# Row layout and load order of the down weights, and v kept in memory by chunks of 1024 columns

## The chip, the cores and the metric

One Trainium2 chip (trn2), all 8 cores running the same program on different data: core c takes sequences 2c and 2c+1 of 16. The metric is the device time of one execution in microseconds, set by the slowest core.

## The reference, cut to what matters

For each of 16 sequences of 2048 tokens and 1024 features, one layer is computed: a layer norm, an attention with 16 heads of 64 columns, and beside it a gated feed-forward part whose weights are int32.

```
xn = layernorm(x)
q, k, v = xn @ Wq.T, xn @ Wk.T, xn @ Wv.T            # 16 heads of 64 columns
out_t   = softmax over the own and the previous block of 64 tokens, times v
w       = block weights from the full causal softmax, decayed and scanned over 32 blocks
kv      = einsum(w, k, v);  out_lin = q @ kv
s       = (mix(out_t, out_lin)) @ Wc.T
h       = silu(xn @ w_gate.T / 127) * (xn @ w_up.T / 127)     # 3072 columns
g       = silu(h @ w_down.T / 127)
out     = x + s * g
```

## The kernel before, in words

Each core works on two sequences, one after the other (b = 0 and 1). A sequence has three stages. In the first, tokens are normalized and transposed, and q, k and v are projected; each result goes to memory (qD, qtD, kD, ktD, vD) in tiles. In the second, the main stage, heads and feed-forward work are woven together; in the third the output is projected and written. Two barriers (line 368) of all engines stand around the main stage.

**v.** The projection of v makes 16 tiles v_st of 128 tokens by 1024 columns. SP stores each (lines 552 to 556) into vD[b], which is kept by pairs of heads: [8 pairs, 128 token rows, 16 chunks x 128 columns]. One tile is thus written as 8 x 128 pieces of 256 bytes. In the main stage `sp_qt` (line 762) issues, for each even head i, the loads of the pair: kt, v, and the shifted copy vsh in two halves (lines 776 to 780). Each partition reads one run of 4 KB. v and kt have two buffers; they are first used one head later (line 1639 for TensorE, line 1337 for VectorE).

**The main stage.** Its order is written out by hand: 17 rounds i of NT = 144 ticks, and in each tick one feed-forward matmul (`pe_ffn`, line 1677) and the attention steps that a table gives for it. Feed-forward index f = 144 i + tick - 54. 576 indices are a block of 512 tokens: 24 gate/up units of 16 matmuls ("gu", hidden columns u), then 192 down matmuls ("dn", 8 output tiles u of 24 matmuls). All five engines' programs are made from the same tick loop, so a DMA's place in a queue is the tick at which its line stands, behind all that its engine has waited for.

**Gate/up weights.** `wgu` has NWG = 4 buffers. In the first block of the first sequence the int32 weights are loaded by POOL with a cast to bf16 (`pool_gu`, line 432, 1 MB read and 512 KB written for each unit). The load of unit u waits until TensorE has consumed unit u - 4 and until SP has stored unit u - 4 in bf16 to scr_gu (`sp_cast`, line 733; semaphores cs). POOL issues three at the stage's start and then unit u + 3 in the middle of unit u (line 464). From the second block on, SP loads the bf16 copies (`sp_gu`, line 782), unit u + 3 at the start of unit u, one load of 512 KB each.

**Down weights.** `wd` has one buffer for one half dh of the 1024 output columns, in four quarters q of 6 x 512 columns. `pool_wd` (line 440) loads a quarter with a cast; the first half is loaded in the whole at the start of the main stage, behind the first three units (line 459), and the second half in the down phase, each quarter when it is free (line 466). `sp_wds` (line 744) stores a quarter in bf16 into scr_wd; for dh = 0 this stands behind the scr_gu stores of units 4 to 7 (line 739), for dh = 1 at the start of down tiles 4 to 7. Later blocks load from scr_wd (`sp_wd`, line 799). TensorE waits for a quarter at the first matmul that needs it (line 1710).

```
self.pool_gu(g, u)            # u = 0, 1, 2
self.pool_wd(g, 0, range(4))  # b == 0, ahead of the tick loop
```

Queues: POOL's DMAs run on the queue q0 (software_dynamic), SP's on q1, ACT's on q10; all three run on the same 16 DMA engines.

Of the kernel before, what the change touches and what calls it, by code (L numbers as in the profile page):

```python
# [7 lines left out]
BF16 = mybir.dt.bfloat16  # L8
I32 = mybir.dt.int32
# [13 lines left out]
NHC = 24  # L23
# [167 lines left out]
class K:  # L191
# [18 lines left out]
    def _declare_io(self):  # L210
        nc = self.nc
        t = lambda n, s, d, k: nc.dram_tensor(n, s, d, kind=k).ap()
        ei = "ExternalInput"
        self.x = t("x", [NB, L, D], F32, ei)
        self.wqkT = t("wqkT", [8, 128, 2 * D], F32, ei)
        self.wvT = t("wvT", [128, 8 * D], F32, ei)
        self.wcT = t("wcT", [128, 8, D], F32, ei)
        self.wguT = t("wguT", [NHC, 128, 2048], I32, ei)
        self.wdT = t("wdT", [NHC, 128, D], I32, ei)
        self.tm_col = t("tm_col", [128, 1], F32, ei)  # L220
        self.tm_row = t("tm_row", [128, SEG], F32, ei)
        self.idec_c = t("idec_c", [128, H], F32, ei)
        self.idec_r = t("idec_r", [128, H * SEG], F32, ei)
        self.mdec_r = t("mdec_r", [128, H], F32, ei)
        self.c_id = t("c_id", [128, 128], BF16, ei)
        self.c_half = t("c_half", [128, 7], F32, ei)
        self.c_qm = t("c_qm", [64, L], BF16, ei)
        self.c_km = t("c_km", [64, L], BF16, ei)
        self.c_tri = t("c_tri", [128, SEG], BF16, ei)
        self.c_neg = t("c_neg", [128, SEG], BF16, ei)  # L230
        self.c_pw = t("c_pw", [128, 128], F32, ei)
        self.c_bd = t("c_bd", [128, 128], F32, ei)
        self.out = t("out", [NB, L, D], F32, "ExternalOutput")
        i = "Internal"
        self.scr_gu = t("scr_gu", [NHC, 128, 2048], BF16, i)
        self.scr_wd = t("scr_wd", [2, 128, NHC, 512], BF16, i)
        self.scr_qk = t("scr_qk", [8, 128, 2 * D], BF16, i)
        self.scr_v = t("scr_v", [128, 8 * D], BF16, i)
        self.xnD = t("xnD", [NB, 4, 128, 8 * 512], BF16, i)
        self.qD = t("qD", [NB, 8, 128, L], BF16, i)  # L240
        self.qtD = t("qtD", [NB, 8, 128, L], BF16, i)
        self.kD = t("kD", [NB, 8, 128, L], BF16, i)
        self.ktD = t("ktD", [NB, 8, 128, NCH * 128], BF16, i)
        self.vD = t("vD", [NB, 8, 128, NCH * 128], BF16, i)
        self.yD = t("yD", [NB, 8, 128, L], BF16, i)
        self.gD = t("gD", [NB, L, D], BF16, i)

# [192 lines left out]
    def pool_wd(self, g, dh, quarters):  # L440

        s = self.sem
        for q in quarters:
            if dh == 1:
                if q < 3:
                    g.wait_ge(s["wf"], q + 1)
                else:
                    g.wait_ge(s["dn"], 4)
                g.wait_ge(s["cd%d" % q], 16)
            g.dma_start(out=self.wd[:, 3072 * q:3072 * q + 3072].rearrange("p (u m) -> p u m", u=6),  # L450
                        in_=self.wdT[6 * q:6 * q + 6, :, 512 * dh:512 * dh + 512].rearrange("u p m -> p u m")
                        ).then_inc(s["pd%d" % q], 16)

    def pool_main(self, g, b):
        s = self.sem
        if b == 0:
            for u in range(NWG - 1):
                self.pool_gu(g, u)
            self.pool_wd(g, 0, range(4))
        for i in range(17):  # L460
            for tick in range(NT):
                f = NT * i + tick - OFF
                kind, u, k = self.ffn_at(f)
                if b == 0 and kind == "gu" and k == 8 and u + NWG - 1 < NHC:
                    self.pool_gu(g, u + NWG - 1)
                if b == 0 and kind == "dn" and u == 3 and k % 6 == 5:
                    self.pool_wd(g, 1, (k // 6,))
                kind, u, k = self.ffn_at(f - LAG_G)
                if kind == "dn" and k == 23:
                    self.pool_g(g, b, u)  # L470
                if tick in YE_AT:
                    back, jp = YE_AT[tick]
                    if 0 <= i - back < 16:
                        self.pool_y(g, b, b * H + i - back, jp)
                if i == 16 and tick == 60:
                    g.wait_ge(s["pcs"], 4 * H * (b + 1))
                    g.dma_start(out=self.wc_sb.rearrange("p (c m) -> p c m", c=8),
                                in_=self.wcT).then_inc(s["wc"], 16)
# [38 lines left out]
    def sp_program(self, sy):  # L517
        s = self.sem
# [4 lines left out]
        for b in range(NB):  # L523
# [27 lines left out]
                sy.dma_start(out=self.scr_v, in_=self.wv_sb).then_inc(s["wst"], 16)  # L551
            for lc in range(NCH):
                sy.wait_ge(s["ve"], b * NCH + lc + 1)
                sy.dma_start(out=self.vD[b].rearrange("g p (c m) -> p g c m", c=NCH)[:, :, lc, :],
                             in_=self.v_st[lc % 3].rearrange("p (g m) -> p g m", g=8)
                             ).then_inc(s["sv%d" % (lc % 3)], 16)
                if lc == 1:
                    self.sp_kt(sy, b, 15)
                if lc == 3:
                    if b > 0:  # L560
                        for k in range(4):
                            sy.wait_ge(s["fo%d" % k], 64 * b)
                    for t in range(2):
                        sy.dma_start(out=self.qd[t][64:128, :], in_=self.c_qm).then_inc(s["qkm"], 16)
                        sy.dma_start(out=self.kd[t][64:128, :], in_=self.c_km).then_inc(s["qkm"], 16)
                    sy.wait_ge(s["sq0"], 48 * (8 * b + 5))
                    self.sp_heads(sy, b, 0)
# [165 lines left out]
    def sp_cast(self, sy, kind, u, k):  # L733

        s = self.sem
        if kind == "gu" and k == 15 and u < NHC:
            sy.wait_ge(s["lc%d" % (u % NWG)], 16 * (u // NWG + 1))
            sy.dma_start(out=self.scr_gu[u], in_=self.wgu[u % NWG]).then_inc(s["cs%d" % (u % NWG)], 16)
            if 4 <= u < 8:
                self.sp_wds(sy, u - 4, 0)  # L740
        if kind == "dn" and k == 0 and 4 <= u < 8:
            self.sp_wds(sy, u - 4, 1)

    def sp_wds(self, sy, q, dh):
        s = self.sem
        sy.wait_ge(s["pd%d" % q], 16 * (dh + 1))
        sy.dma_start(out=self.scr_wd[dh, :, 6 * q:6 * q + 6, :],
                     in_=self.wd[:, 3072 * q:3072 * q + 3072].rearrange("p (u m) -> p u m", u=6)
                     ).then_inc(s["cd%d" % q], 16)

    def sp_heads(self, sy, b, i):

# [9 lines left out]
    def sp_qt(self, sy, b, i):  # L762

        s = self.sem
        n = b * H + i
        j = i % 2
        p, r0 = i // 2, 64 * (i % 2)
        if i >= 2:
            sy.wait_ge(s["y"], 2 * (n - 1))
        for half in range(2):  # L770
            sy.dma_start(out=self.qtd[j][64 * half:64 * half + 64, :],
                         in_=self.qtD[b, p, r0:r0 + 64, :]).then_inc(s["lt%d" % j], 16)
        if i % 2 == 0:
            if i >= 4:
                sy.wait_ge(s["y"], 2 * (n - 2))
            sy.dma_start(out=self.kt[p % 2], in_=self.ktD[b, p]).then_inc(s["lk%d" % (p % 2)], 16)
            sy.dma_start(out=self.v[p % 2], in_=self.vD[b, p]).then_inc(s["lk%d" % (p % 2)], 16)
            sy.dma_start(out=self.vsh[p % 2][0:64, :], in_=self.vD[b, p][0:64, :]).then_inc(s["lk%d" % (p % 2)], 16)
            sy.dma_start(out=self.vsh[p % 2][64:128, 128:L],
                         in_=self.vD[b, p][64:128, 0:L - 128]).then_inc(s["lk%d" % (p % 2)], 16)  # L780

    def sp_gu(self, sy, b, u):
        s = self.sem
# [15 lines left out]
    def sp_wd(self, sy, b, blk, dh, quarters):  # L799

        s = self.sem
        B = 4 * b + blk
        for q in quarters:
            if dh == 0:
                if blk > 0 and q == 0:
                    sy.wait_ge(s["dn"], 8 * B)
            elif q < 3:
                sy.wait_ge(s["wf"], 3 * B + q + 1)
            else:
                sy.wait_ge(s["dn"], 8 * B + 4)  # L810
            if B == 1 and dh == 0:
                sy.wait_ge(s["cd%d" % q], 32)
            sy.dma_start(out=self.wd[:, 3072 * q:3072 * q + 3072].rearrange("p (u m) -> p u m", u=6),
                         in_=self.scr_wd[dh, :, 6 * q:6 * q + 6, :]).then_inc(s["wd%d" % q], 16)


    def act_program(self, a):
# [953 lines left out]
```

## Time and profile before

| what | us |
|---|---|
| median of 3 runs | 2333.81 (2331.13 to 2338.83) |
| the profiled execution | 2331.21 |
| its span, slowest core (core 2) | 2329.7 |
| spans of the 8 cores | 2305.5 to 2329.7 |
| TensorE busy (matmuls) | 2113.5 (91%) |
| VectorE busy | 1648.0 (71%) |
| ScalarE busy | 1277.0 (55%) |
| POOL busy | 205.7 (9%) |
| data moved by DMA | 400.79 MB, 172 GB/s on average |

The profile is one execution as seen by core 2. On this core the first main stage lasts from 238 to about 1180 us and the second starts at 1413 us. "Share" of DMA is the time that packets took over that of 16 engines; it can pass 1 a little. The granted clock of TensorE is near 0.96 on all cores.

### The profile page before, as it was taken

The page shows a single profiled execution, that of the slowest core. Times are in us where ns is not written, and L with a number is a line of the kernel's source. Part 1 is how long each engine was busy: PE and PEld are TensorE (multiplying, and loading weights), DVE is VectorE, ACT ScalarE, POOL GpSimd, SP SyncE. Part 2 cuts the span into 40 slices and gives each one's busy share as a digit, 9 for nine tenths or more (in the row PEclk, how much of TensorE's full clock was granted, in tenths as well). Part 3 has the DMA queues.
Part 4 walks back from the last instruction along what each step waited for, and adds up shares of the span by engine and source line. Part 5 has one row for each costly group of instructions (what it writes and reads, how often), then busy time and mean ns, then how long its engine had stood idle before and what let it go on. Part 6 is the DMA issues. An engine that isn't in the chain of part 4 may idle for free.

```text
span 2329.7 us, 60101 instructions; the slowest of 8 cores (2305.5 to 2329.7 us)
## 1 busy us (share of the span) xinstructions
PE 2113.5 (91%) x21120; PEld 1107.7 (48%) x21120; DVE 1648.0 (71%) x3367; ACT 1277.0 (55%) x3171; POOL 205.7 (9%) x273
## 2 busy tenths in 40 slices
PE   3899488999999999999668997999999999999976
PEld 2444144445555555555324443555555555555542
DVE  5433367879989988997434304998998899899832
ACT  2324356657767766775103235776676777677610
POOL 1000101100000000001230000001000000100024
PEclk9999689999999999999789998999999999999988
DMA  8896999674555545444997446454544553544298
GB/s 207 204 253 165 191 225 223 144 229 120 147 144 173 150 116 185 119 115 143 239 301 262 172 129 220 124 151 128 174 150 125 184 149 114 173 143 126 85 228 252
DMA packets 167332, 400.79 MB, mean 172 GB/s; under 512 B 51840, under 2 KB 74624, under 8 KB 165376
## 3 DMA queue, kind: packets, MB, share of 16 engines
q1 hardware_dynamic: 140560, 323.53, 46.2%
q0 software_dynamic: 18480, 46.15, 10.9%
q10 hardware_dynamic: 8000, 27.27, 3.6%
q8 instruction: 177, 2.90, 0.5%
q14 instruction: 115, 0.94, 0.1%
HBM read 317.18 MB, written 109.05 MB: 183 GB/s over the span
## 4 chain that ended last, share of the span: by engine, by line
PE 77%; DMA 13%; DVE 4%; issue 2%; SPq 1%; ACT 1%; POOL 0%; DVEq 0%; POOLq 0%; ACTq 0%
PE ps_xy L1697 25%; PE ps_xy L1715 14%; PE ps_s L1579 7%; PE ps_s L1469 5%; PE ps_pm L1646 5%; PE ps_s L1484 3%; DMA pool<-wguT 3%; PE ps_pm L1608 3%; PE ps_xy L1469 3%; DMA pool<-yD 2%; DMA pool<-x 2%; PE ps_xy L1484 2%; PE ps_s L1435 2%; DMA kD<-pool 2%; PE ps_pm L1618 1%
## 5 line engine op out<-in xcount | busy, mean ns | idle before, releaser
L1697 PE MATMUL ps_xy<-pool 128*128 128x512 bf16 x3072 | 782.3, 383 | 41.5 <-DMA pool<-wguT 39.2
L1239 DVE TENSOR_REDUCE nm<-ps_s 128x1 f32<-128x1024 f32 (+5 forms) x544 | 528.3, 977 | 109.8 <-PE ps_s L1579 107.0
L980 ACT ACTIVATE pool<-ps_s,nm 128x1024 bf16<-128x1024 f32 (+5 forms) x544 | 498.6, 920 | 60.5 <-DVE nm L1239 58.1
L1697 PEld LDWEIGHTS ps_xy<-pool 128*128 128x128 bf16 x3072 | 284.4, 98 | 345.0 <-issue 72.5
L1715 PE MATMUL ps_xy<-pool 128*128 128x512 bf16 x1536 | 386.4, 380 | 13.2 <-DMA pool<-wdT 9.8
L1343 DVE TENSOR_TENSOR pool<-pool 128x1024 bf16<-128x1024 bf16 (+7 forms) x768 | 364.6, 529 | 20.9 <-ACT pool L1011 10.7
L1579 PE MATMUL ps_s<-pool 128*128 128x512 bf16 (+3 forms) x992 | 276.8, 353 | 19.1 <-ACT pool L980 10.8
L1715 PEld LDWEIGHTS ps_xy<-pool 128*128 128x128 bf16 x1536 | 142.1, 98 | 164.8 <-issue 25.3
L1037 ACT ACTIVATE pool<-ps_xy 128x512 f32<-128x512 f32 x192 | 114.8, 598 | 176.5 <-PE ps_xy L1697 175.8
L1646 PEld LDWEIGHTS ps_pm<-pool 128*128 128x128 bf16 x4352 | 168.3, 99 | 73.5 <-issue 13.6
L965 ACT ACTIVATE pool<-ps_s,nm 128x128 bf16<-128x128 f32 x512 | 180.2, 378 | 31.6 <-PE ps_pm L1608 23.6
L1646 PE MATMUL ps_pm<-pool 128*128 128x64 bf16 x4352 | 177.5, 194 | 6.9 <-DVE pool L1343 3.2
L1469 PE MATMUL ps_s<-pool 128*128 128x512 bf16 x688 | 159.8, 389 | 22.1 <-DVE pool L1165 13.7
L487 POOL DMA_DIRECT2D yD<-pool x128 | 67.5, 531 | 1179.3 <-ACT pool L1027 1179.3
L1357 DVE SCALAR_TENSOR_TENSOR pool<-pool,ps_xy 128x512 f32<-128x512 f32 x192 | 131.2, 683 | 48.5 <-ACT pool L1037 43.1
L1579 PEld LDWEIGHTS ps_s<-pool 128*128 128x128 bf16 x992 | 88.7, 98 | 113.3 <-issue 46.9
L1367 DVE TENSOR_TENSOR pool<-pool,ps_xy 128x512 bf16<-128x512 f32 x192 | 131.0, 682 | 14.2 <-PE ps_xy L1697 12.3
L1233 DVE TENSOR_REDUCE nm<-ps_s 128x8 f32<-128x1024 f32 x64 | 78.2, 1222 | 67.9 <-PE ps_s L1569 67.6
L1469 PEld LDWEIGHTS ps_s<-pool 128*128 128x128 bf16 x688 | 67.5, 100 | 103.9 <-issue 32.1
L965 ACT ACTIVATION_READ_ACCUMULATOR pool<-ps_s,nm 128x1 f32 x512 | 111.3, 217 | 0.0
L1435 PE MATMUL ps_s<-pool 128*128 128x512 bf16 x352 | 85.3, 403 | 28.5 <-DMA pool<-yD 28.4
L980 ACT ACTIVATION_READ_ACCUMULATOR pool<-ps_s,nm 128x1 f32 x544 | 110.5, 203 | 0.0
(119 smaller groups left out, 2414.7 us busy)
## 6 DMA issues: line engine op xcount, KB each, us to landing
pool<-scr_gu SPq DMA_DIRECT2D x168, 512.0 KB, 3.8
pool<-scr_wd SPq DMA_DIRECT2D x56, 768.0 KB, 6.2
pool<-qtD SPq DMA_DIRECT2D x64, 256.0 KB, 5.7
pool<-x SPq DMA_DIRECT2D x64, 256.0 KB, 9.1
out<-pool ACTq DMA_DIRECT2D x64, 256.0 KB, 7.4
pool<-wguT POOLq DMA_DIRECT2D x24, 512.0 KB, 10.5
scr_gu<-pool SPq DMA_DIRECT2D x24, 512.0 KB, 10.8
pool<-x ACTq DMA_DIRECT2D x20, 512.0 KB, 9.8
```

The lines of the kernel that those rows point to most:

```text
L965: inst = a.activation(out=self.Ew[:, 128 * j:128 * j + 128], in_=self.ring[sl][:, 128 * kk:128 * kk + 128], func=AF.Exp, bias=self.nm[hp][ ...
L980: a.activation(out=self.E[:, e0:e0 + w], in_=self.ring[sl][:, 0:w], func=AF.Exp, bias=self.nm[hp][:, j:j + 1], accum_out=self.acc[hp][:, j ...
L1239: ch.did(v.tensor_reduce(out=self.nm[n % 2][:, j:j + 1], in_=self.ring[sl][:, 0:w], axis=AXX, op=ALU.max, negate=True), s["mx"], NPC * n + ...
L1343: ch.did(v.tensor_tensor(out=self.kwb[n % NKB][:, (lo - 16 * jp) * 64:1024] .rearrange("p (r e t) -> p r e t", e=32, t=2), in0=w.unsqueeze ...
L1357: ch.did(v.scalar_tensor_tensor(out=self.ag, in0=self.th[U % 2], scalar=1.0, in1=self.ps_x, op0=ALU.add, op1=ALU.mult), s["a"], 2 * U + 1)
L1367: ch.did(v.tensor_tensor(out=self.h[:, 512 * (u % NHC):512 * (u % NHC) + 512], in0=self.ag, in1=self.ps_y, op=ALU.mult), s["a"], 2 * U + 2)
L1435: mm = t.matmul(self.out_unit(lc)[:, 512 * oh:512 * oh + 512], self.yf[q % 2][:, 512 * jc + 128 * (lc % 4):512 * jc + 128 * (lc % 4) + 128 ...
L1469: mm = t.matmul(ps[:, 512 * k:512 * k + 512], self.wqk_sb[p][:, D * j + 128 * dc:D * j + 128 * dc + 128], self.xn[:, c0:c0 + 512], start=d ...
L1579: mm = t.matmul(ps[:, 512 * k:512 * k + e], self.qd[n % 2][:, 128 * c:128 * c + 128], self.kd[n % 2][:, m0 + 512 * k:m0 + 512 * k + e], st ...
L1646: mm = t.matmul(self.ps_m[:, 64 * j0:64 * j0 + 64], self.kwb[n % NKB][:, 128 * j0:128 * j0 + 128], v, start=M == 0 and j0 == 0, stop=M == ...
L1697: mm = t.matmul(self.ps_x if part == 0 else self.ps_y, self.wgu[U % NWG][:, 1024 * part + 128 * dc:1024 * part + 128 * dc + 128], self.xb[ ...
L1715: mm = t.matmul(self.ps_x if o % 2 == 0 else self.ps_y, self.h[:, 512 * k + 128 * tc:512 * k + 128 * tc + 128], self.wd[:, 512 * k:512 * k ...
```

## The change

Three things are changed. The int32 down weights are laid out by the host as [2 halves, 4 quarters, 128 partitions, 3072], so that a quarter is one run of 12 KB per partition in place of six runs of 2 KB; scr_wd has the same layout in bf16. The loads of the first half move from the start of the main stage into the tick loop, one quarter in the middle of units 8, 11, 14 and 17, each behind the load of unit u + 3; their stores move from behind the scr_gu stores of units 4 to 7 to those of units 16, 18, 20 and 22. And vD becomes [128 token rows, 16 chunks, 1024 columns]: a tile of v is stored as 128 runs of 2 KB, and the pair loads read runs of 256 bytes, 16 (or 15) per partition.

```diff
-        self.wdT = t("wdT", [NHC, 128, D], I32, ei)
+        self.wdT = t("wdT", [2, 4, 128, 3072], I32, ei)
-        self.scr_wd = t("scr_wd", [2, 128, NHC, 512], BF16, i)
+        self.scr_wd = t("scr_wd", [2, 4, 128, 3072], BF16, i)
-        self.vD = t("vD", [NB, 8, 128, NCH * 128], BF16, i)
+        self.vD = t("vD", [NB, 128, NCH, D], BF16, i)
...
-            g.dma_start(out=self.wd[:, 3072 * q:3072 * q + 3072].rearrange("p (u m) -> p u m", u=6),
-                        in_=self.wdT[6 * q:6 * q + 6, :, 512 * dh:512 * dh + 512].rearrange("u p m -> p u m")
-                        ).then_inc(s["pd%d" % q], 16)
+            g.dma_start(out=self.wd[:, 3072 * q:3072 * q + 3072], in_=self.wdT[dh, q]).then_inc(s["pd%d" % q], 16)
...
-            self.pool_wd(g, 0, range(4))
...
                 if b == 0 and kind == "gu" and k == 8 and u + NWG - 1 < NHC:
                     self.pool_gu(g, u + NWG - 1)
+                if b == 0 and kind == "gu" and k == 8 and u in (8, 11, 14, 17):
+                    self.pool_wd(g, 0, ((u - 8) // 3,))
...
-                sy.dma_start(out=self.vD[b].rearrange("g p (c m) -> p g c m", c=NCH)[:, :, lc, :],
-                             in_=self.v_st[lc % 3].rearrange("p (g m) -> p g m", g=8)
-                             ).then_inc(s["sv%d" % (lc % 3)], 16)
+                sy.dma_start(out=self.vD[b][:, lc, :], in_=self.v_st[lc % 3]).then_inc(s["sv%d" % (lc % 3)], 16)
...
-            if 4 <= u < 8:
-                self.sp_wds(sy, u - 4, 0)
+            if u >= 16 and u % 2 == 0:
+                self.sp_wds(sy, (u - 16) // 2, 0)
...
-        sy.dma_start(out=self.scr_wd[dh, :, 6 * q:6 * q + 6, :],
-                     in_=self.wd[:, 3072 * q:3072 * q + 3072].rearrange("p (u m) -> p u m", u=6)
-                     ).then_inc(s["cd%d" % q], 16)
+        sy.dma_start(out=self.scr_wd[dh, q], in_=self.wd[:, 3072 * q:3072 * q + 3072]).then_inc(s["cd%d" % q], 16)
...
-            sy.dma_start(out=self.v[p % 2], in_=self.vD[b, p]).then_inc(s["lk%d" % (p % 2)], 16)
-            sy.dma_start(out=self.vsh[p % 2][0:64, :], in_=self.vD[b, p][0:64, :]).then_inc(s["lk%d" % (p % 2)], 16)
-            sy.dma_start(out=self.vsh[p % 2][64:128, 128:L],
-                         in_=self.vD[b, p][64:128, 0:L - 128]).then_inc(s["lk%d" % (p % 2)], 16)
+            v = self.vD[b][:, :, 128 * p:128 * p + 128]
+            sh = self.vsh[p % 2].rearrange("p (c m) -> p c m", c=NCH)
+            sy.dma_start(out=self.v[p % 2].rearrange("p (c m) -> p c m", c=NCH), in_=v).then_inc(s["lk%d" % (p % 2)], 16)
+            sy.dma_start(out=sh[0:64], in_=v[0:64]).then_inc(s["lk%d" % (p % 2)], 16)
+            sy.dma_start(out=sh[64:128, 1:NCH], in_=v[64:128, 0:NCH - 1]).then_inc(s["lk%d" % (p % 2)], 16)
...
-            sy.dma_start(out=self.wd[:, 3072 * q:3072 * q + 3072].rearrange("p (u m) -> p u m", u=6),
-                         in_=self.scr_wd[dh, :, 6 * q:6 * q + 6, :]).then_inc(s["wd%d" % q], 16)
+            sy.dma_start(out=self.wd[:, 3072 * q:3072 * q + 3072], in_=self.scr_wd[dh, q]).then_inc(s["wd%d" % q], 16)
...
-    wd = np.asarray(L0_ffn_w_down).reshape(D, NHC, 128).transpose(1, 2, 0)
+    wd = np.asarray(L0_ffn_w_down).reshape(2, 512, 4, 6, 128).transpose(0, 2, 4, 3, 1).reshape(2, 4, 128, 3072)
```

## Rows read from the trace of the kernel before

**Rows 1.** The page's busy line of TensorE, and who waited for whom on TensorE.
```profile
PE 2113.5 (91%) x21120; PEld 1107.7 (48%) x21120; DVE 1648.0 (71%) x3367; ACT 1277.0 (55%) x3171; POOL 205.7 (9%) x273
...
PE ps_xy L1697 <- DMA pool<-wguT: 39.2, 3, 23.7
```

**Rows 2.** Timeline of TensorE: start, us, line, operation, [idle before, releaser].
```profile
252.18 3.14 PE L1697 MATMUL ps_xy<-pool 128*128 128x512 bf16 x7
...
265.99 1.89 PE L1697 MATMUL ps_xy<-pool 128*128 128x512 bf16 x8
291.56 4.46 PE L1697 MATMUL ps_xy<-pool 128*128 128x512 bf16 x12 [23.67 <-DMA pool<-wguT]
...
334.41 3.14 PE L1697 MATMUL ps_xy<-pool 128*128 128x512 bf16 x7 [7.79 <-DMA pool<-wguT]
...
394.75 2.98 PE L1697 MATMUL ps_xy<-pool 128*128 128x512 bf16 x7 [7.69 <-DMA pool<-wguT]
...
431.07 1.89 PE L1715 MATMUL ps_xy<-pool 128*128 128x512 bf16 x8 [0.40 <-DVE pool L1367]
```

**Rows 3.** Timeline of POOL's queue at the start of the main stage.
```profile
238.73 1.59 POOL L438 DMA_DIRECT2D pool<-wguT  x3 [125.97 <-SPq L370]
240.29 3.33 POOL L450 DMA_DIRECT2D pool<-wdT  x4
243.56 0.61 POOL L438 DMA_DIRECT2D pool<-wguT  x1
```

**Rows 4.** Busy us of each engine in two stretches, with clock, DMA share and GB/s.
```profile
238.70:410.00 171.30, 124.52 (x1137) 60.69 (x1138) 107.22 (x213) 87.19 (x242) 18.25 (x32) 0.83 1.01 217
410.00:431.00 21.00, 20.66 (x313) 11.75 (x311) 19.66 (x46) 15.12 (x39) 2.12 (x4) 1.00 0.68 192
```

**Rows 5.** POOL's queue (packets, MB, share) in 273:278 (wdT), then 291:294 (wguT).
```profile
q0 software_dynamic: 803, 0.81, 114.5%
...
q0 software_dynamic: 145, 0.53, 106.3%
```

**Rows 6.** SP's queue: scr stores in 297:302, then 4 KB loads in 593:600.
```profile
q1 hardware_dynamic: 264, 1.01, 61.0%
...
q1 hardware_dynamic: 559, 1.93, 102.6%
```

**Rows 7.** SP's queue with vD stores: alone in 1380:1410, then among loads, 204:210.
```profile
q1 hardware_dynamic: 9664, 2.43, 31.2%
...
DMA packets 2183, 1.39 MB, mean 231 GB/s; under 512 B 1962, under 2 KB 1962, under 8 KB 2183
q1 hardware_dynamic: 2183, 1.39, 108.6%
```

**Rows 8.** Timeline of TensorE in the down phase of the first block.
```profile
462.50 1.46 PE L1715 MATMUL ps_xy<-pool 128*128 128x512 bf16 x6 [2.19 <-DMA pool<-wdT]
467.29 1.24 PE L1715 MATMUL ps_xy<-pool 128*128 128x512 bf16 x5 [3.33 <-DMA pool<-wdT]
...
475.06 1.03 PE L1715 MATMUL ps_xy<-pool 128*128 128x512 bf16 x4 [4.27 <-DMA pool<-wdT]
```

**Rows 9.** SP's queue waiting, and landing of vD stores (1380:1412) and qD stores (1250:1360).
```profile
SPq L572 <- DMA vD<-pool: 4.1, 2, 2.1
...
DMA to landing us min/median/max: 2.5/2.6/2.7
...
DMA to landing us min/median/max: 2.0/2.1/5.7
```

**Rows 10.** SP's queue at head 6, and the first scr_gu load's landing (594:596).
```profile
591.85 0.43 SPq L777 DMA_DIRECT2D pool<-vD  x1
592.33 1.52 SPq L778 DMA_DIRECT2D pool<-vD  x1
593.90 0.60 SPq L779 DMA_DIRECT2D pool<-vD  x1
594.59 2.08 SPq L789 DMA_DIRECT2D pool<-scr_gu  x2
...
DMA to landing us min/median/max: 10.6/10.6/10.6
```

**Rows 11.** Gate/up matmuls done from 238 to 592 and to 608 (count behind x).
```profile
238.00:592.00 354.00, 163.52 (x624) 0.91 0.79 189
...
238.00:608.00 370.00, 175.62 (x672) 0.91 0.79 191
```

**Rows 12.** Core 5, TensorE near the start of the second main stage.
```profile
1438.85 1.46 PE L1697 MATMUL ps_xy<-pool 128*128 128x512 bf16 x6 [1.69 <-DMA pool<-scr_gu]
```

**Rows 13.** SP's queue waiting for a down quarter before its store.
```profile
SPq L746 <- DMA pool<-wdT: 36.5, 2, 32.1
```

## The prediction

> **What bounds the kernel now.** The page comes first: TensorE is busy 91% of the span, so a wait of TensorE is nearly always time of the kernel [rows 1]. The list of who waited for whom then shows one large wait of TensorE on a transfer in the main stage: 39.2 us in 3 waits for the int32 gate/up weights [rows 1]. The timeline places them. Of the 24 units of the first block, unit 3 waits 23.67 us, unit 9 waits 7.79 us and unit 18 waits 7.69 us, and the down phase begins at 431.07 us [rows 2]. Without the waits the 24 units take 431.07 - 252.18 - 39.15 = 139.7 us, 5.8 us each. POOL's own queue shows why unit 3 is so late: its load is issued behind four quarters of down weights, 6.3 MB read and 3.1 MB written [rows 3]. But the table of busy times warns that this is not only order: from the stage's start to 410 us the DMA engines have a share of 1.01, and only in the last 21 us does it fall to 0.68 [rows 4]. What is taken out of the way of unit 3 must pass before the down phase all the same. So the gain is not 39 us; it is what TensorE's work can cover once the same transfers are spread, and that is a sum of DMA work.
>
> **Prices of the DMA work.** While wdT alone runs, POOL's queue lands 0.81 MB in 5 us, 162 GB/s; while wguT alone runs, 0.53 MB in 3 us, 177 GB/s [rows 5]. A gate/up unit (0.524 MB) thus costs 3.0 us, say 3.1, and a down quarter (0.786 MB) 4.9 us. A bf16 store runs at 1.01 MB in 61% of 5 us, 331 GB/s: 1.6 us for a unit, 2.4 us for a quarter [rows 6]. Loads of 4 KB runs go at 1.93 MB in 7 us, 276 GB/s [rows 6]: the loads of an odd head (1.05 MB) cost 3.8 us, those of a pair head (2.6 MB) 9.3 us.
>
> **Rows of the down weights.** wdT packets are 1 KB as written, wguT packets 4 KB, and the rates stand at 162 to 177: four times the run brings 9%. The bounds for 12 KB runs are no gain (the cast limits both) and the ratio of time in packets, 0.81 MB in 114.5% against 0.53 MB in 106.3% per us, some 18%. I take the 9%, as these are the two rates on the clock: 4.5 us for a quarter, 1.6 us less for four. The first four lie inside the DMA sum below. The second half is loaded in the down phase, where TensorE waits 2.19, 3.33 and 4.27 us for its quarters in turn [rows 8], so 1.6 us come off there (0 to 4). For scr_wd a quarter was one run of 6 KB per partition before and is after: nothing. POOL's issue of 768 runs becomes one of 128; hidden, since POOL is busy 9% [rows 1].
>
> **The order.** (1) With no down quarter ahead, unit 3's load follows unit 2's directly. Rows 3 have it issued at 243.6 us behind three casts that share the engines with 3.5 MB of SP's loads; 4 x 3.1 us and about 13 us of these are done near 265 us, and TensorE wants it at 265.99 + 1.89 = 267.9 us [rows 2]. No wait, or 1 to 2 us. (2) Units 4 to 8 want 4.7 us of DMA (load and store) per 5.8 us, plus 3.8 us for a head: covered. So unit 8 begins near 297 us, and its middle, where the first quarter is issued, is at 300 us. (3) From there to the landing of unit 23's load the queues must pass 13 unit loads (40.3 us), 12 unit stores (19.2), four quarters (18.0), the two quarter stores that stand ahead (4.8), a pair head with the new v (9.3 + 1.6) and one odd head (3.8): 97 us, ending at 397 us. The stretch before kept the share at 1.01 but with slices of gaps; for such gaps I add 7%, 7 us: 404 us. (4) TensorE reaches unit 23 without waits at 297 + 15 x 5.8 = 384 us. So some 20 us of waits remain, later and in smaller pieces, against 39.2: 19 us gained. Bounds: with no gaps and the three units of lookahead used in full, 11 us remain (28 gained); if all the DMA work from the start is simply the same 171 us less the two late stores and the faster rows, the gain is 6 us.
> What stands behind the moved steps: POOL's load of a first-half quarter waits for nothing, so nothing on POOL is held; the next unit load in POOL's queue is 4.5 us later, which is in the sum. SP's store of a quarter was held 32.1 us at unit 4, and with it the scr_gu stores behind it [rows 13]; after the change its quarter has landed long before, save quarter 3, issued at unit 17 and stored at unit 22, some 29 us apart. The second half's loads wait for these stores too: the last one is issued near unit 23, some 35 us ahead of its use. TensorE needs quarter 3 only behind 18 down matmuls. All three are covered; if the queue is 10 us behind, they still are.
>
> **v.** The stores: 9664 packets of 256 bytes take 31.2% of 30 us, 15.5 ns each, 1.0 us for a tile [rows 7]. As runs of 2 KB (the qD store's shape) a tile lands in 2.1 us instead of 2.6 [rows 9]. TensorE is the bound of that phase, so it counts only where SP waits for the last store ahead of the barrier, 2.1 us twice [rows 9]: 0.5 us twice, 1.0 us gained.
> The loads: 2048 + 1024 + 960 = 4032 packets for a pair in place of 256. No row shows a load in such pieces. Below, by the stores alone at 15.5 ns: 3.9 us against 1.03 MB at 276 GB/s, 3.7 us; nearly free. Above, by the stretch where 1962 such stores run among long loads: 6.5 us of share less 0.89 MB at 276 GB/s leaves 3.3 us, 27 ns each [rows 7], 6.8 us for a pair, 3.1 us more. A pair's loads follow each other in one queue, so they are nearer the first, but loads run slower than stores by 331/276; I take 21 ns, 5.3 us, **1.6 us more per pair**.
> The Trainium skill ("DMA: Bandwidth & Descriptors", Specifications) speaks against this part: it puts the smallest transfer at line rate at 512 bytes. Taken as half rate for 256 bytes, an estimate of mine from that page, a pair would take 7.4 us, 3.7 us more, and the sum would come out 11 us worse. The store rows contradict it when they run alone (16.5 bytes per ns and engine against 17 for the long loads), so the sum goes by the rows.
> Where it is paid: v itself is wanted a head later, 50 us. But the scr_gu load behind it in SP's queue is wanted soon. At head 6 it is issued at 594.59 and lands 10.6 us later, at 605.2 [rows 10]; it holds unit 42, which starts when 672 matmuls are done, at 608 [rows 11], as 624 / 16 = 39 were at 592. The slack is 2.8 us; seven heads have this place (rounds 2, 6, 10 and 14, less the first one, which lies in the sum above); in the down phases nothing near waits. 1.6 is under 2.8: nothing lost. At the start of the second main stage unit 3's load stands behind v as well, and core 5 already waits 1.69 us there [rows 12]: 1.6 us lost. SP's issue slots may grow (one was held 1.52 us [rows 10]), but they are held by the same queue, so that is no second cost.
>
> **Sum.** 19 + 1.6 + 1.0 - 1.6 = 20 us. The profiled execution took 2331.2 us (span 2329.7 and 1.5 around it), so 2311; the median of the runs stands 2.6 higher, so 2314 us. Since the slowest cores show the longest waits, I round to 2313.
>
> **Rivals.** (A) The order's gain is given back: the DMA engines were never free, the waits of units 9 and 18 only grow. For: the share of 1.01 [rows 4]. Against: it includes 3.1 MB for which TensorE stood still 23.67 us in one piece. Gain 6 + 1 to 2: 2326. (B) The short loads decide, slower than before: if a packet of 256 bytes loads in 40 ns, a pair takes 10.1 us, 6.4 more; the seven places cost 6.4 - 2.8 = 3.6 us each, 25 us, and the two starts 5 us each beyond the sum: 35 - 20 = 15 us slower, 2348. It decides from about 34 ns (4.9 us more). For: reads in short runs have no row, and slack is 2.8 us. Against: 27 ns is the worst that rows 7 give. (C) The cast gains from 12 KB runs by 18% or more, and nearly all waits go: 39 + 4: 2291. (D) The order does nothing: it could, if unit 3 were late for SP's loads; then 2333. But the SP loads issued at the same time land by then and the wait ends with POOL's queue [rows 2, 3].
>
> **Numbers.** The forecast 0.57, A 0.17, B 0.12, C 0.09, D and the rest 0.05. A measurement of this kernel tells 0.3%, 7 us, from nothing. A splits between faster and same. Faster 0.77, same 0.12, slower 0.11. The range reaches from 28 + 4 + 3 us of gain (2299) to A and the first part of B, 2332.
>
> **What would show it.** In the profile after: no wait of TensorE near 268 us, smaller waits for wguT between units 17 and 23 with a sum near 20 us, the down phase beginning near 412 us, share near 1 only from 300 us; waits for wdT of about 8 us; v loads with 4032 packets for a pair and a landing 1 to 3 us later; waits for scr_gu up by 1 to 3 us. It is wrong if waits for wguT still sum to over 32 us, or if scr_gu waits pass 10 us.

## The result, and the profile after

| | us |
|---|---|
| before, median of 17 runs | 2331.13 |
| after, median of 17 runs | 2326.56 |
| ratio after to before | 0.9978 (0.9969 to 0.9988) |
| profiled execution after, and its span (core 6) | 2324.9, 2323.3 |

The ratio is taken over the runs in which no core was slowed by a lower granted clock; three of the 17 runs after had such cores and took 7 to 12% longer. The change takes off 0.22%, 5 us, where 20 us had been forecast. A second measurement on another chip gave 0.9969 (0.9958 to 0.998). That is rival A's time, 2326.

The waits of TensorE after the change (who waited for whom, core 6):

```profile
PE ps_xy L1692 <- DMA pool<-wguT: 31.2, 4, 13.7
...
PE ps_s L1553 <- SPq L370: 8.0, 2, 4.1
...
PE ps_xy L1692 <- DMA pool<-scr_gu: 5.4, 4, 1.9
PE ps_xy L1710 <- DMA pool<-wdT: 5.2, 3, 3.8
```

The one long wait at unit 3 [rows 2] is gone, but four others stand in its place. The timeline of TensorE, with the idle time in brackets, shows where:

```profile
279.37 3.15 PE L1692 MATMUL ps_xy<-pool 128*128 128x512 bf16 x7 [8.06 <-DMA pool<-wguT]
...
330.21 4.85 PE L1692 MATMUL ps_xy<-pool 128*128 128x512 bf16 x11 [5.11 <-DMA pool<-wguT]
...
383.74 2.76 PE L1692 MATMUL ps_xy<-pool 128*128 128x512 bf16 x6 [13.71 <-DMA pool<-wguT]
...
403.64 1.69 PE L1692 MATMUL ps_xy<-pool 128*128 128x512 bf16 x5 [4.36 <-DMA pool<-wguT]
...
426.45 1.89 PE L1710 MATMUL ps_xy<-pool 128*128 128x512 bf16 x8 [0.40 <-DVE pool L1362]
```

The weight loads counted between them make these units 4, 12, 18 and 21 of 0 to 23; the last line is the first matmul of the down phase. As the cores of one run differ by up to 12 us, I compare means over all eight cores of each profile, read from their timelines: the time from the first matmul of the main stage to the first matmul of the down phase ("first block" from here on) was 188.7 us before and is 184.5 after; on the second chip it was 187.0. The mean sum of waits for wguT fell from 35.7 to 28.4 us, that for wdT from 7.3 to 5.3, that for scr_gu rose from 2.0 to 3.8. Each of these means comes from one profile. Two profiles of the same kernel on two chips differ by some 2.5 us in the first block (184.5 and 187.0 here), so differences of that size between runs say nothing.

POOL's own queue shows where the longest wait comes from. Unit 18's load is issued at 374.60 us, after POOL had waited 24.60 us for the bf16 store of unit 14 to land:

```profile
349.45 0.56 POOL L450 DMA_DIRECT2D pool<-wdT  x1
374.60 0.53 POOL L438 DMA_DIRECT2D pool<-wguT  x1 [24.60 <-DMA scr_gu<-pool]
```

The loads of units 12, 18 and 21 are also each the next one behind a moved quarter in POOL's queue.

The table of busy times after (same columns as rows 4) shows the DMA engines just as full as before:

```profile
239.20:300.00 60.80, 44.89 (x305) 19.20 (x311) 36.12 (x65) 33.68 (x103) 4.70 (x9) 0.78 0.95 212
300.00:410.00 110.00, 84.13 (x858) 44.45 (x871) 75.39 (x158) 57.54 (x153) 12.25 (x23) 0.89 1.03 215
410.00:426.00 16.00, 15.47 (x266) 9.26 (x268) 15.17 (x36) 10.87 (x22) 2.14 (x4) 1.00 0.74 232
```

And the queue of SP after shows something new. Columns are start, time held at issue, line:

```profile
243.24 0.60 SPq L774 DMA_DIRECT2D pool<-vD  x1
243.88 18.47 SPq L775 DMA_DIRECT2D pool<-vD  x1
262.39 0.93 SPq L776 DMA_DIRECT2D pool<-vD  x1
263.42 16.09 SPq L735 DMA_DIRECT2D scr_gu<-pool  x5
...
354.33 11.40 SPq L775 DMA_DIRECT2D pool<-vD  x1
```

The second load in short runs holds SP for 18.47 us, and the first scr_gu store comes at 263.4; before it came at 249 to 250 us. At the later heads, where the DMA engines are less full, the hold is 3.7 to 7.6 us; at the start of the second main stage it is 17.1.

### The profile page after: what moved, and what is told of

Read it like the earlier page. It is cut to its first block, busy times and chain, and to the rows that moved or that the text cites. A ratio compares the mean times of both kernels' runs of the same rounds, so it can differ in the third digit from the quotient of the medians.

```text
span 2323.3 us, 59767 instructions; the slowest of 8 cores (2293.6 to 2323.3 us)
## 1 busy us (share of the span) xinstructions
PE 2080.9 (90%) x20786; PEld 1109.0 (48%) x21120; DVE 1647.4 (71%) x3367; ACT 1277.2 (55%) x3171; POOL 203.9 (9%) x273
## 3 DMA queue, kind: packets, MB, share of 16 engines
q1 hardware_dynamic: 172304, 323.53, 46.7%
## 4 chain that ended last, share of the span: by engine, by line
PE 74%; DMA 11%; SPq 4%; issue 4%; DVE 4%; ACT 2%; DVEq 0%; ACTq 0%; POOL 0%; POOLq 0%
PE ps_xy L1692 23%; PE ps_xy L1710 14%; PE ps_s L1574 7%; PE ps_s L1464 6%; PE ps_pm L1641 5%; PE ps_s L1479 3%; PE ps_xy L1464 3%; DMA pool<-yD 2%; DMA pool<-wguT 2%; SPq L775 2%; PE ps_pm L1603 2%; PE ps_xy L1479 2%; PE ps_s L1430 2%; DMA pool<-x 1%; PE ps_pm L1613 1%
## 5 line engine op out<-in xcount | busy, mean ns | idle before, releaser
L1692 PE MATMUL ps_xy<-pool 128*128 128x512 bf16 x2895 | 745.0, 384 | 41.6 <-DMA pool<-wguT 31.2
L1710 PE MATMUL ps_xy<-pool 128*128 128x512 bf16 x1462 | 368.5, 380 | 10.6 <-DMA pool<-wdT 5.2
L1574 PE MATMUL ps_s<-pool 128*128 128x512 bf16 (+3 forms) x961 | 269.3, 352 | 41.1 <-ACT pool L975 21.1
L1464 PEld LDWEIGHTS ps_s<-pool 128*128 128x128 bf16 x688 | 67.6, 100 | 103.7 <-issue 32.1
```

The source lines that it names most:

```text
L1464: mm = t.matmul(ps[:, 512 * k:512 * k + 512], self.wqk_sb[p][:, D * j + 128 * dc:D * j + 128 * dc + 128], self.xn[:, c0:c0 + 512], start=d ...
L1574: mm = t.matmul(ps[:, 512 * k:512 * k + e], self.qd[n % 2][:, 128 * c:128 * c + 128], self.kd[n % 2][:, m0 + 512 * k:m0 + 512 * k + e], st ...
L1692: mm = t.matmul(self.ps_x if part == 0 else self.ps_y, self.wgu[U % NWG][:, 1024 * part + 128 * dc:1024 * part + 128 * dc + 128], self.xb[ ...
L1710: mm = t.matmul(self.ps_x if o % 2 == 0 else self.ps_y, self.h[:, 512 * k + 128 * tc:512 * k + 128 * tc + 128], self.wd[:, 512 * k:512 * k ...
```

## The experiments

Ratios are to the kernel before, with the 95% interval; "first block" is the mean over eight cores as above. Four theories were on trial. **H**: the missing gain went into SP's held issue. **P**: v costs its packets only. **W**: the first block is bound by the sum of DMA work, wherever in it a transfer stands. **C**: it is bound by a chain, each weight load waiting for the bf16 store of the unit four before, which stands behind head loads in SP's queue.

**One part at a time.**

Without v:
```diff
-        self.vD = t("vD", [NB, 128, NCH, D], BF16, i)
+        self.vD = t("vD", [NB, 8, 128, NCH * 128], BF16, i)
```


> The whole change but with v kept and loaded as before (order of the down quarters and their rows alone). Theory H (SP is held 17 to 19 us while it issues the short-run loads of v at the start of the main stage and 11 us at head 2, so the scr_gu stores behind them and with them POOL's next weight loads come late): the holds go, the first down phase begins 170 to 176 us after the start of the main stage in place of the 184.5 us (mean of the cores) of the changed kernel, and the kernel is 0.990 to 0.994 of before. Theory W (the DMA engines have no work to give away, v costs only its own packets): 180 to 184 us, ratio 0.996 to 0.999.


0.9954 (0.993 to 0.9978), first block 184.4. Repeated on another chip:


> Order and rows as changed, v as before, once more as the base for the next three: 0.9954 as measured (0.993 to 0.998), the first down phase 184 us after the stage's start.


0.9955 (0.9939 to 0.9972), 181.8. The ratio falls between the two theories, the first block where W had it. H was wrong as the main cause: the holds are gone (the store of unit 0 is issued at 248), and the first block is hardly better than with v (184.5, 187.0). Without v the kernel gains some 10 us, so half of the forecast's 20 is missing without v too.

v alone on the kernel before:


> Only the new layout of v on the kernel before. Theory H: the hold at the stage's start costs little here, as POOL's queue is full of down quarters anyway, the one at head 2 costs 3 to 8 us; with 1.5 us at the start of the second main stage and 2 us gained at the barriers the ratio is 1.001 to 1.004. Theory W: 3 us more of packets in the first block, ratio 1.000 to 1.002.


1.0025 (1.0011 to 1.004), first block 193.9 against 188.7, scr_gu waits 5.6 against 2.0. So v loses some 6 us, as H had it; the interval reaches into W's range too. Of the 5.2 us in the first block 3.2 are waits for wguT (38.9 against 35.7).

The order alone:
```diff
-            self.pool_wd(g, 0, range(4))
...
+                if b == 0 and kind == "gu" and k == 8 and u in (8, 11, 14, 17):
+                    self.pool_wd(g, 0, ((u - 8) // 3,))
```


> Only the new order of the down quarters on the kernel before, rows of 2 KB and v as before. Theory H: most of the 19 us that the prediction gave to the order, ratio 0.991 to 0.995. Theory W: the gain is 4 to 6 us, ratio 0.997 to 0.999.


0.9995 (0.9984 to 1.0006), 189.5. Less gained than either theory had: alone, the order brings nothing that can be measured. Unit 3 waits no more, but the profile of core 2 has waits of 8.36, 1.63, 5.45, 12.55 and 9.74 us, 37.7 in all, against 39.2.

The rows alone (wdT and scr_wd):


> Only the new rows of the int32 and bf16 down weights on the kernel before. Prediction's price: 1.6 us in each half, so 2 to 4 us, ratio 0.998 to 0.999; if the cast is slowed by 2 KB runs by the share of time in packets (18%), 4 to 8 us, 0.997; if the cast alone is the limit, 1.000.


0.9973 (0.9963 to 0.9983): 6 us, at the top of the bounds. The landing of the four second-half loads on core 2 fell from a median of 13.2 to 12.1 us, the mean sum of waits for wdT from 7.3 to 6.0; the first block is 188.7 as before. One profile does not show where the rest of the 6 us lies, and this stays open.

**What fills the first block.** A kernel that leaves out the first half's down loads and stores in the first block, and so computes that half wrongly:
```diff
-                if b == 0 and kind == "gu" and k == 8 and u in (8, 11, 14, 17):
-                    self.pool_wd(g, 0, ((u - 8) // 3,))
...
-            if u >= 16 and u % 2 == 0:
-                self.sp_wds(sy, (u - 16) // 2, 0)
```


> Order, rows and v as in the run without v, but the loads and bf16 stores of the first half of the down weights are left out in the first block (the first half of the down result is wrong, and later blocks use the second half's weights for both): about 28 us of DMA work taken out of the stretch, the chain of gate/up loads and stores as it was. Theory W: the down phase begins 24 to 28 us earlier, 156 to 161 us after the stage's start; ratio 0.983 to 0.986. Theory C: the wait at unit 4 stays and the later ones shrink by half, 168 to 176 us; ratio 0.989 to 0.993.


0.9896 (0.9881 to 0.991), first block 164.2, 20.2 under the run without v. Between the theories, in W's direction: some 70% of the 28 us of work taken away came back as time.

The stores of scr_gu on ScalarE's queue, issued at matmul 2 of their unit in place of matmul 15:
```diff
-            sy.dma_start(out=self.scr_gu[u], in_=self.wgu[u % NWG]).then_inc(s["cs%d" % (u % NWG)], 16)
...
+        if b == 0 and kind == "gu" and k == 2 and u < NHC:
+            a.wait_ge(s["lc%d" % (u % NWG)], 16 * (u // NWG + 1))
+            a.dma_start(out=self.scr_gu[u], in_=self.wgu[u % NWG]).then_inc(s["cs%d" % (u % NWG)], 16)
```


> The base with the scr_gu stores issued by ScalarE's queue at matmul 2 of their unit, in place of SP's: same work, same order of everything else, but no store stands behind head loads. Theory C: the wait at unit 4 and the long one near unit 15 shrink to under 5 us each, the first down phase at 170 to 178 us, ratio 0.990 to 0.994. Theory W: 182 to 187 us, ratio 0.994 to 0.998.


0.9961 (0.9945 to 0.9976), first block 181.5 against 181.8 for the base on the same chip: near what W expected. The timeline of core 2:

```profile
273.47 2.14 PE L1699 MATMUL ps_xy<-pool 128*128 128x512 bf16 x6 [2.76 <-DMA pool<-wguT]
...
369.98 2.76 PE L1699 MATMUL ps_xy<-pool 128*128 128x512 bf16 x6 [5.18 <-DMA pool<-wguT]
...
397.23 4.08 PE L1699 MATMUL ps_xy<-pool 128*128 128x512 bf16 x11 [10.57 <-DMA pool<-wguT]
```

As means over the cores, the wait at unit 4 falls from 5.7 to 2.5 us and that at unit 18 from 12.2 to 4.6, as C had it, while the one at unit 21 grows from 3.1 to 9.4. But the run does not decide against C by itself, for two reasons. The sum of waits for wguT did fall, from 26.5 to 19.7 us; what ate the 7 us is in part the edit itself. ScalarE now waits for each weight load before it can issue the store, some 33 us a core in all, and TensorE waits more for ScalarE: 11.2 us in the first block against 6.9. On core 2, the base first:

```profile
PE ps_s L1575 <- ACT pool L976: 4.5, 7, 1.3
```
```profile
PE ps_s L1581 <- ACT pool L975: 8.5, 7, 2.7
...
ACT pool L975 <- DMA pool<-wguT: 11.7, 4, 5.1
```

And the chain is shorter, not gone: POOL still waits 94 us for scr_gu stores (mean), against 123. What limits a chain theory is the DMA share over the first block, 0.97 in the base and 0.985 here: a chain alone would leave the engines gaps, and they had few.

Pair loads of heads 0 and 2 late:
```diff
+                if b == 0 and i in (0, 2) and tick == DEFER:      # DEFER = 100
+                    self.sp_pair(sy, b, i)
```


> Order and rows as changed, v as before, and in the first block the loads of kt, v and vsh of heads 0 and 2 issued at tick 100 instead of tick 0: the same DMA work, but the scr_gu stores no longer stand behind 1.5 MB of loads. Theory C: the wait at unit 4 (5 to 9 us) goes and the one near unit 15 (10 to 16 us) shrinks to under 8, the down phase begins 168 to 177 us after the stage's start (184.4 without this edit), ratio 0.990 to 0.993. Theory W: the waits come later with the same sum, 182 to 185 us, ratio 0.995 to 0.997.


0.9943 (0.9928 to 0.9957), 175.4. The first block is where C had it, the ratio between the theories; the next runs allow another reading.

Also qt of heads 0 to 3:


> The base with the loads of kt, v, vsh (heads 0 and 2) and of qt (heads 0 to 3) of the first block at tick 100. Theory C: 4.7 MB of loads now leave the stores' way: the first down phase at 168 to 174 us, 3 to 8 us less than with the pair loads alone late (175.4), ratio 0.990 to 0.993. Theory W: 180 to 185 us, ratio within 0.002 of the base.


0.9908 (0.9892 to 0.9923), 172.6; and again


> The best version once more: 0.9908 (0.989 to 0.993), the first down phase 172 to 174 us after the stage's start.


0.9913 (0.9896 to 0.9929), 172.9. **This is the best kernel of the study, 20 us under the one before.** Its waits on core 2:

```profile
311.80 3.94 PE L1704 MATMUL ps_xy<-pool 128*128 128x512 bf16 x11 [2.24 <-DMA pool<-wguT]
...
358.81 2.77 PE L1704 MATMUL ps_xy<-pool 128*128 128x512 bf16 x6 [4.60 <-DMA pool<-wguT]
...
391.97 0.59 PE L1704 MATMUL ps_xy<-pool 128*128 128x512 bf16 x2 [2.12 <-DMA pool<-wguT]
```

W as written, with 180 to 185 us or close to it, missed in all three. The transfers of the whole kernel are the same, but not what must pass before the weights: 2.0 MB of head 0's loads no longer compete with units 0 to 5, and those of heads 2 and 3 fall at or behind the last weight loads. The busy table of core 2 over its first block, without v and here, shows a shorter block with fuller engines:

```profile
230.24:406.49 176.25, 142.73 (x1426) 72.53 (x1450) 126.80 (x258) 101.69 (x276) 19.08 (x36) 0.90 0.97 228
```
```profile
233.08:401.97 168.89, 143.14 (x1426) 72.89 (x1449) 127.34 (x259) 102.29 (x280) 19.12 (x36) 0.91 0.99 227
```

As means over the cores, share times length is 179 and 176 us of DMA time without v and 170 in both late runs, at a share of 0.97 and 0.985. So most of the gain is DMA work that left the block. The same edits also shortened C's chain (POOL's waits for scr_gu stores, 123 us in the base, are 97 to 100 here), and no run takes the two apart.

The same lateness with the old order:


> Rows as changed, v as before, kt, v, vsh and qt of the first heads at tick 100, but the first half of the down weights at the start of the stage, stores behind units 4 to 7, as before. If only the sum of DMA work counts (theory W), it stands within 0.002 of the version with the new order, and its first wait, at unit 3, is 10 to 20 us long. If the order matters once the head loads are out of the way (its early gap can then be used), it is 0.004 or more behind: 0.994 to 0.997 of before.


0.9947 (0.9929 to 0.9965), 183.6. W expected the two orders within 0.002 of each other, and they are 0.0034 apart on one chip: a sum alone does not set the time either. The order is worth 8 us here (10.7 in the first block, where the DMA time is 178 us against 170), though nothing alone:

| ratio to before | head loads at tick 0 | late |
|---|---|---|
| rows, old order | 0.9973 | 0.9947 |
| rows, new order | 0.9954, 0.9955 | 0.9908, 0.9913 |

With intervals of 0.001 to 0.002 either way, the 0.002 that the order brings in the first column is at the edge of what can be told.

**Loads ahead of the barrier.** The casts of units 0 to 3 issued in the first stage:


> Order and rows of the down weights as changed, v as before, and the int32 loads of units 0 to 3 issued before the barrier, into the buffers of x that are free by then. 12.4 us of cast loads leave the full stretch for one where the DMA share is 0.3 to 0.5. Theory W (the stretch is bound by the sum of DMA work): the down phase begins 12 us earlier than in the run without v, 170 to 174 us after the start of the main stage; ratio 0.989 to 0.992. Theory C (a chain is the bound: weight load, its bf16 store behind SP's head loads in one queue, then the next load into that buffer): 2 to 6 us, 178 to 182 us, as the stores still stand behind 3.5 MB of loads; ratio 0.993 to 0.995.


0.9979 (0.9964 to 0.9994). The first block is 176.9, between the theories, but the main stage begins at 246.6 in place of 234: the casts ran at 110 us, among the q and k stores, and what was gained later was lost there. Free on the average was not free at that time.

**v.** The pair's loads in twelve pieces, ten ticks apart:


> The changed kernel with the three loads of v of a pair cut into twelve (four chunks each), issued one every 10 ticks of the even head: as many packets of 256 bytes, but SP is never held for long. Theory H (v costs by holding SP's issue, and with it what stands behind): ratio 0.994 to 0.997 of before, as without the v part (0.9954). Theory P (the packets themselves cost DMA time that TensorE must pay): as the changed kernel, 0.997 to 0.999.


0.9969 (0.9954 to 0.9983), 184.9: the interval holds both theories. The late pair loads with the new v:


> The kernel with the pair loads of heads 0 and 2 late (0.9943), with v in its new layout. If v costs in the first block by holding SP's issue ahead of the scr_gu stores (theory H), it is 3 to 6 us behind that kernel, at the first down phase; if it costs 1.6 us for each deadline missed, at the start of the second main stage above all, 2 to 3 us, and the first down phase is within 1.5 us of 175.4.


0.9935 (0.9906 to 0.9964) against 0.9943, first block 173.7 against 175.4. So with the pair loads late the new v costs nothing that can be measured, though SP is held as before: 11.48 and 18.77 us on core 2.

```profile
256.63 11.48 SPq L784 DMA_DIRECT2D pool<-vD  x1
...
378.33 18.77 SPq L784 DMA_DIRECT2D pool<-vD  x1
```

The 3 to 6 us that H expected of the hold are not there. The two kernels were measured on two chips.

All heads late, at tick 60, and two relatives:


> Order and rows as changed, v as before, and the loads of qt, kt, v and vsh of every head issued at tick 60 of the head in place of tick 0 (they are used one head later). Theory C (the bf16 stores stand behind head loads in SP's queue, and the next weight load waits for them): the wait at unit 4 is gone or under 3 us and the first down phase begins 165 to 174 us after the stage's start (175.4 with the pair loads of two heads late); ratio 0.989 to 0.993. Theory W (sum of DMA work): no better than 175, ratio 0.994 to 0.996, as later heads meet no wait anyway.


1.0169 (1.0153 to 1.0186). On the kernel before:


> The same lateness alone, on the kernel before. Theory C: unit 3 still stands behind the down quarters in POOL's queue, so the first wait stays at 15 to 24 us, and the second (4 to 8 us) shrinks: ratio 0.996 to 0.999. If the lateness alone brings what it brings with the new order (9 us and more), the order of the down quarters has no part in it: 0.994 or less.


1.0217 (1.02 to 1.0234). With the new v:


> The changed kernel with the same lateness, v in its new layout. Theory H (SP is held while it issues the short runs): the hold at tick 60 stops the scr_gu stores behind it in the first block as at tick 0, so it stands 4 to 9 us behind the same kernel with v as before: ratio 0.993 to 0.996. Theory P (the packets' own time, about 1.6 us for a pair, or a near deadline only): 0 to 3 us behind it.


1.0222 (1.0201 to 1.0243). All three expectations failed, for one reason that none of them weighed. A block starts at tick 54 of every fourth head, so tick 60 puts the pair's loads right ahead of the gate/up loads that the next units need. In the first of the three:

```profile
PE ps_xy L1693 <- DMA pool<-scr_gu: 39.7, 11, 6.1
```

In the first block tick 60 helps nothing either (184.5 in the first of the three): the store of unit 0 stands at tick 69, so head 0's loads are still ahead of it, and head 2's are still ahead of the last weight loads. Tick 100 is behind the stores of units 0 and 1. Beyond that they say little on C or W, but two things are of use: a deadline of the scr_gu loads, once missed, is paid by TensorE in full; and there the new v costs more (scr_gu waits 46.7 against 37.2 us as means, 9.5 us over some 13 waits), under 1 us each. The changed kernel again, on that chip:


> The changed kernel as it is, once more, so that it stands beside the others on one chip: 0.9978 as before (0.996 to 0.999). With it the run without the v part (0.9954) says what v costs: 0.0024, 5.6 us, as the v part alone on the kernel before (1.0025).


0.9969 (0.9958 to 0.998), as given above. Between this and the runs without v lie 3.5 to 5.6 us.

## Why the prediction was wrong

**The bound** was read rightly: the waits for wguT are the ones that moved, and the warning that the DMA share of 1.01 leaves little to give away was the truth of the case, though it was given 0.17 as rival A. That A's time came out is in part luck: A had 6 us from the order and the faster rows together and 1 to 2 from the rest. Measured are some 6 from the rows, 0 to 4 from the order, and 4 to 6 lost by v. The other sign named, waits for wguT over 32 us in sum, did not come (28.4, where about 20 was forecast).

**The step that failed is "The order", the term of 19 us.** Alone it is 0, with the rows some 4 us. From 300 us on the sum had 13 unit loads and four quarters, 58.3 us, for POOL's queue, and 37.1 for SP's. Without v, in 300 to 406 us of core 3:

```profile
q0 software_dynamic: 2719, 10.75, 66.4%
q1 hardware_dynamic: 3215, 12.22, 34.9%
```

SP's 34.9% of 106 us is 37.0, as summed. POOL's 66.4% is 70.4 us, 12 more. Three things in the step were mis-sized or wrong:

- The cast price. 177 GB/s came from 3 us in which wguT ran alone [rows 5]. Over 240 to 425 us POOL's queue had, before, without v and in the best kernel:

```profile
q0 software_dynamic: 6784, 16.12, 56.0%
```
```profile
q0 software_dynamic: 4288, 16.26, 57.1%
```
```profile
q0 software_dynamic: 4288, 16.26, 55.9%
```

  16.12 MB in 56.0% of 185 us is 156 GB/s, 16.26 in 57.1% is 154. At 155 a unit costs 3.4 us and not 3.1, a quarter 5.1 and not 4.5: 6 us more for the 13 loads and four quarters after 300 us, and 1 us ahead of it. Rows 5 held this already. The price of the stores had been taken by the time in packets, that of the casts by the clock; by the time in packets, 0.53 MB in 106.3% of 3 us is 166 GB/s and 0.81 MB in 114.5% of 5 us is 141.
- "(2) Units 4 to 8 ... covered". Unit 4 waits 2.7 to 8.8 us without v (5.9 in the mean). On core 3 its load is issued only at 268 us, when the store of unit 0, issued at 248, has landed behind 3.5 MB of head loads. I had priced work and no round trip. The same chain, load, store, next load into that buffer, held the loads of units 9 and 10 beyond 300 us, so that 15 unit loads and not 13 fell into the full stretch, 7 us more:

```profile
268.24 0.53 POOL L438 DMA_DIRECT2D pool<-wguT  x1 [30.14 <-DMA scr_gu<-pool]
...
301.70 0.53 POOL L438 DMA_DIRECT2D pool<-wguT  x1 [14.08 <-DMA scr_gu<-pool]
303.29 0.53 POOL L438 DMA_DIRECT2D pool<-wguT  x1 [1.06 <-DMA scr_gu<-pool]
```

  Meanwhile the engines' share from 262 to 300 us was 0.92, and what did not pass then was missing later.
- The head loads were taken as fixed. They were the part that could be moved: with them late, the order gives 8 us and the whole 20.

The two sizes together, 6 and 7 us, are close to the 12 us measured above, and to the 11 to 15 by which the first block without v (184.4, 181.8) misses the forecast's 169 to 171 (404 + 5.8 against a start at 239). It is an estimate: the 7 us laid by for gaps were not needed (the share was 1.02), and what took their place is open.

**Rows of the down weights.** 9% was taken, 3.2 us in all. Measured 6.3 (3.9 to 8.6) alone. The direction was right, the size half.

**v, the stores.** The last tile lands sooner; TensorE's waits at the two barriers fall from 9.3 to 8.1 us in sum (mean of cores), 1.2 where 1.0 was priced.

**v, the loads.** The packet price was right. In 584 to 591 us of the kernel after:

```profile
DMA packets 2661, 1.77 MB, mean 253 GB/s; under 512 B 2374, under 2 KB 2374, under 8 KB 2660
...
q1 hardware_dynamic: 2660, 1.76, 105.6%
```

  7.39 us of share less 1.15 MB at 276 GB/s leaves 3.2 us for 2374 packets, 22 ns each against 21. At head 6 the first scr_gu load lands 17.3 us after the head's first load, against 16.4, well inside the slack of 2.8; no wait is seen there. In the first block 3.2 us were taken for two pairs. With v alone 5.2 are measured, 3.2 of them in waits for wguT; with the new order 0.1 and 5.2 in two pairs of profiles; with late pair loads none. The sentence that a held issue "is no second cost" overlooked that SP's next instructions are stores on which POOL waits, and the first of them came 14 us later; but no run shows a time that this cost. At the start of the second main stage the 1.6 us were right in kind: means of scr_gu waits up by 1.8 (3.6 in the run with v alone). v as a whole loses 4 to 6 us where the pair loads stand at tick 0, not 0.6. In the run with v alone 5.2 in the first block and 3.6 of scr_gu waits, less 1.2 at the barriers, make 7.6 us against 5.8 measured (2.6 to 9.4). What the Trainium skill says ("DMA: Bandwidth & Descriptors", Specifications), that under 512 bytes a transfer falls below line rate, holds here in the mild form: 22 ns for 256 bytes is 11.6 bytes per ns, against 17 for long loads. The store rows did not contradict it, as the prediction had it: it set their 16.5 bytes per ns against the 17 of long loads, while long stores ran at 331 GB/s, 20.7 per engine [rows 6].

**A misread row.** The 32.1 us of rows 13 is not a store held at unit 4. SP's timeline of the kernel before places it:

```profile
429.90 0.38 SPq L795 DMA_DIRECT2D pool<-xnD  x1
462.43 5.11 SPq L747 DMA_DIRECT2D scr_wd<-pool  x2
```

It is the second half's store at the start of down tile 4, and nothing behind it was urgent. The after-profile has it too, 28.1 us. No term of the sum hung on it, but the text claimed a benefit that did not exist.

**The second half's quarters** were priced at 1.6 us; waits for wdT fell by 2.0 (mean of cores).

## What to carry to other kernels

Where the DMA share is 1 over a stretch, taking a transfer out of one wait's way only chooses who waits next; first ask which of the transfers in it are not wanted yet, and move those out of the stretch. Take a queue's rate from the whole stretch, not from its cleanest 3 us. Take all prices by one measure, the clock or the time in packets. And where a buffer is free only when its store has landed, price that round trip beside the work: the store's place in its queue decides when the next load can start.

## What was not expected of the hardware

One load of 1024 runs of 256 bytes, issued behind one of 2048, held its queue for 3.7 to 7.6 us where the DMA engines were less full and 18.5 us where they were full; loads of the same bytes in 4 KB runs were held 0.45 to 2.7 us. POOL's casting loads ran at 151 to 158 GB/s of bf16 over 240 to 425 us, with down rows of 2 KB or of 12 KB, while stores and loads of bf16 ran at 276 to 331 GB/s. And two edits that were worth 0 to 0.2% and 0.3% alone gave together 0.6%; that each alone only moved the wait to where the other's transfers stood is my reading, not a test.
